# A spectrum's copy moved ahead of a projection block, the bias split moved to the start, and the last two gates cut in halves

## The chip, the cores and the metric

The kernel runs on all 8 cores of one Trainium2 chip, one batch element of 1024 tokens by 512 channels on each; the cores exchange nothing. The chip is two dies of four cores (0 to 3 and 4 to 7). The metric is the device time of the slowest core, in microseconds (us). Three runs of the kernel before gave 418.45, 419.11 and 419.25 us, so the median is 419.11. Differences under about 0.2% (0.8 us) can't be told from no change.

## The reference

```python
# x: (8, 1024, 512)
x = x + attn(layernorm(x))
x = x + ffn(layernorm(x))

def attn(u):                       # a gated long convolution
    up = u @ in_w + in_b           # 512 -> 1536 channels
    uc = causal_depthwise_conv3(up) + short_b
    x0, x1, v = split(uc)          # 512 channels each
    k = filter_mlp(position) * decay          # three sine layers, 64 wide
    vx = v * x1
    y = irfft(rfft(vx, 2048) * rfft(k, 2048))[:1024] + vx * filt_bias
    return (y * x0) @ out_w + out_b

def ffn(x):                        # 16 blocks of 128 hidden units, 4 chosen per token
    mask = top4(softmax(x @ router_w.T + router_b))
    h = relu((x @ w1.T + b1) where mask)
    return (h where mask) @ w2.T + b2
```

## The kernel before

The program is written engine by engine: each engine has its list of steps in the source's order, and semaphores tie the lists together. An engine runs its list strictly in order, so a step that waits holds all that stand behind it. Nothing is scheduled by a planner.

**First part, the filter and the projections.** Tokens are normalized and transposed; `in_w` is split in two 16-bit parts, and TensorE projects the twelve blocks of 128 channels in the order of `ORDER` (`project(s)`, three matmuls for each product, L349 to L351). ScalarE takes each block out of PSUM in two copies (`evacuate(s)`, L681 and L689) and VectorE adds the two other taps of the short convolution (`short_conv(s)`, L937 and L940, which count `cv_2`). `evacuate(s)` waits for `cv_2` of s - 1, as it writes the buffer `up[s % 2]` that `short_conv(s - 2)` has read. A three-layer sine network makes the filter's taps: `take_layer(n)` on ScalarE (L664), `filter_step(n, i)` on VectorE, `sine(n)` on ScalarE.

**The transform.** The real Fourier transform of length 2048 is a `butterfly(tr)` on VectorE (19 steps) and then dense matmuls with cosines and sines: `forward(n)` (L433), four of them for each of four halves (filter channels in halves, then signal channels in halves). Each `forward(n)` writes two banks of PSUM, in turn the pairs 0 and 6 (`pair_bank`). For the filter, `take_k(n)` on ScalarE (L709) copies the two banks to `spec_k` and counts `k_ev`; `forward(n)` waits for `k_ev` of n - 1, that is for the copy that freed its banks two steps earlier. For the signal, `multiply(i)` on VectorE (L1033), `combine(i)` on GpSimd (L1355, L1356), `high_y(i)` on ScalarE (L719) and `low_y(i)` on VectorE (L1121) make the product's 16-bit parts. `transpose_vx(h, r)` (L407) and `take_vx(h, r)` (L703) turn the signal for its transform.

**The way back.** `inverse(i)` on TensorE, `take_iv(i)` on ScalarE (L724), `inverse_butterfly(h)` on VectorE (L1180 to L1207) and `gate(g)` (L1148), which multiplies channel group g of the convolution by `x0` for all 1024 tokens at once. Groups 0 and 1 follow the first inverse butterfly, groups 2 and 3 the second. The output projection sums over the four groups: `out_bias(n)` (L525), a matmul with the bias row in two 16-bit parts in `ob_16`, then `out_part(n, g)` (L530) for each token tile n of 128. `op_mm` counts finished tiles. Rows of `ob_16` come from `out_b`, a piece of `nyq_k` at partitions 64 to 96 that two small DMAs of ScalarE's queue fill (L742): ScalarE makes the upper part (L770), VectorE subtracts it to make the lower (L1139).

**The second part** (residual, norm, router, then 32 blocks of the feed-forward layer) starts with the first finished tile: `residual` (L1223), `norm_h` (L1232), `transpose_h` (L544), `mlp_in` and `mlp_out` (L349 to L351) and `add_block` (L1288).

TensorE's order around the gates, which the change leaves as it is apart from one wait:

```python
out_chunk(0, range(GH)); ...; out_chunk(1, range(GH))
for n in range(NTT):
    pe.wait_ge(g_d, NG - 1)
    out_part(n, NG - 2)
for n in range(NTT):
    pe.wait_ge(g_d, NG)
    out_part(n, NG - 1)
out_chunk(1, range(GH, NG - 1))
```

Here NG is 4, GH is 2, NTT is 4 (tiles in half of the tokens) and NT is 8.

Of the kernel before, what the change touches and what calls it, by code (L numbers as in the profile page):

```python
# [17 lines left out]
ALU = mybir.AluOpType  # L18
# [30 lines left out]
def build(nc, a, out):  # L49
    ctx = ExitStack()  # L50
    with ctx:
# [292 lines left out]
        def _(pe):  # L344
# [247 lines left out]
            def out_chunk(m, groups):  # L592
                for g in groups:
                    pe.wait_ge(g_d, g + 1)
                    for n in range(m * NTT, (m + 1) * NTT):
                        out_part(n, g)
# [46 lines left out]
        def _(act):  # L643
# [111 lines left out]
            fn(spare[:, 2:3], eps[:, :], ACT.Sqrt)  # L755
            take_layer(1)
            root(slice(HALF, NT), tables["meanvar"], tables["std"], ag_d, sd_d)
            fn(spare[:, 3:4], eps[:, :], ACT.Sin)
# [9 lines left out]
            split_inw(3)  # L768
            act.wait_ge(ob_in, 32)
            fn(ob_16, out_b, ACT.Copy, scale=SW).then_inc(ob_h, 1)  # L770
            sine(2)
# [5 lines left out]
            complete_inverse()  # L777
            split_inw(4)
            act.wait_ge(inw_l, 4)
            evacuate(2)  # L780
            take_k(0)
            evacuate(3)
# [73 lines left out]
        def _(dve):  # L856
# [224 lines left out]
            for t in range(HALF, NT):  # L1081
                split_x(t)
            for i in range(5):
                filter_step(2, i)
# [51 lines left out]
            for i in range(NPAIR, 2 * NPAIR):  # L1136
                low_y(i)
            dve.wait_ge(ob_h, 1)
            stt(ob_16[32:33, :], out_b[32:33, :], SW, ob_16[32:33, :], ALU.mult, ALU.subtract).then_inc(ob_l, 1)  # L1139

            def gate(g):

                h, gi = divmod(g, GH)
                dve.wait_ge(ib_d, NDI * (h + 1))
                dve.wait_ge(cv_2, NJ if h else NJ - NG + g + 1)
                if g == 0:
                    dve.wait_ge(pt_d, 2 * NPAIR)
                stt(gated[h][:, gi, :].rearrange("p (j q) -> p j q", j=NT), yconv[:, :, gi, :], 1.0 / L,  # L1148
                    x0[:, g, :].rearrange("p (j q) -> p j q", j=NT), ALU.mult, ALU.mult).then_inc(g_d, 1)

# [58 lines left out]
            for h in range(NHALF):  # L1209
                inverse_butterfly(h)  # L1210
                for g in range(GH * h, GH * h + GH):
                    gate(g)
                if h == 0:
                    for s in (10, 11):
# [128 lines left out]
        def _(pool):  # L1343
# [35 lines left out]
            for i in range(2 * NPAIR):  # L1379
                combine(i)  # L1380
            pool.wait_ge(g_d, NG)
            for i in range(EARLY_W):
# [119 lines left out]
```

## Time and profile before

| | before |
|---|---|
| median of three runs | 419.11 us (418.45 to 419.25) |
| the profiled execution, its device time | 419.5 us |
| its slowest core, first to last instruction | 417.9 us (core 5) |
| its other cores | 416.7, 416.2, 389.0, 387.5, 417.6, 387.9, 387.9 us (cores 0 to 4, 6, 7) |
| granted TensorE clock, mean | 0.918 to 0.923 on cores 0, 1, 4, 5; 0.996 to 1.000 on cores 2, 3, 6, 7 |
| busy time of core 5 | TensorE 390.9 us (94%), VectorE 311.4 (75%), ScalarE 160.9 (39%), GpSimd 80.3 (19%) |

The profile shows one execution. Times in the views run from the first instruction of the core that is shown, so the same step stands up to 1.5 us apart on two cores. A row of the timeline gives start and length, the engine, the line, the operation with what it writes and reads, its shapes and count, and in brackets how long the engine had been idle before it and who released it. The granted clock is a share of 2.4 GHz. An fp32 matmul leaves two records. The device time stands 1.6 us above the slowest span.

### The profile page before, as it was taken

The numbers are of one execution on the slowest core, as the hardware profiler recorded it, in microseconds if no ns is written. First come the engines' busy times: TensorE is split into PE (matmuls) and PEld (weight loads), VectorE is DVE, ScalarE is ACT, GpSimd is POOL, SyncE is SP. The second block draws the span as 40 slices with busy tenths as digits, with TensorE's granted clock in tenths as the row PEclk, the third lists the DMA queues.
The fourth block names the chain that finished last, engine by engine and source line by source line (L and its number), as shares of the span: only waits on it lengthen the run. The fifth ranks groups of instructions, "written<-read, shape, count | busy, mean of one in ns | idle before, by whom it ended". The sixth has DMA issues, their size and how long they took to land.

```text
span 417.9 us, 5780 instructions; the slowest of 8 cores (387.5 to 417.9 us)
## 1 busy us (share of the span) xinstructions
PE 390.9 (94%) x1820; PEld 209.6 (50%) x1820; DVE 311.4 (75%) x495; ACT 160.9 (39%) x199; POOL 80.3 (19%) x51
## 2 busy tenths in 40 slices
PE   1679989999999999997999999999999999999995
PEld 0433466566868885842466444444444444444441
DVE  3978999999796999997477775756556446456667
ACT  2886442515405353550244564564421221222220
POOL 0005100000057760001660444335200000000000
PEclk9999999999999999998888888888888888899999
DMA  7993300000000040292701132210000200000002
GB/s 195 335 293 140 100 0 2 0 2 0 2 1 0 2 152 4 99 218 66 183 21 52 51 100 80 73 51 2 0 2 1 103 0 0 2 1 1 2 0 100
DMA packets 15017, 25.43 MB, mean 61 GB/s; under 512 B 1798, under 2 KB 6022, under 8 KB 14988
## 3 DMA queue, kind: packets, MB, share of 16 engines
q1 hardware_dynamic: 14688, 24.94, 19.8%
q8 instruction: 15, 0.25, 0.3%
q10 hardware_dynamic: 300, 0.13, 0.1%
q14 instruction: 14, 0.11, 0.1%
HBM read 22.96 MB, written 2.10 MB: 60 GB/s over the span
## 4 chain that ended last, share of the span: by engine, by line
PE 70%; DVE 18%; issue 8%; DMA 2%; ACT 2%; DVEq 1%; SPq 0%; ACTq 0%
PE ps L349 18%; PE ps L350 18%; PE ps L351 18%; PE ps L433 9%; PE ps L530 4%; DMA x_sb<-in_x 2%; DVE xres L1288 1%; DVE x L937 1%; DVE prod_even L1033 1%; DVE prod_odd L1033 1%; PE ps L398 1%; PE ps L544 1%; DVE y_parts L1121 1%; DVE stats L884 1%; PE ps L407 1%
## 5 line engine op out<-in xcount | busy, mean ns | idle before, releaser
L1288 DVE SCALAR_TENSOR_TENSOR xres<-ps,pick,xres 128x512 f32<-128x512 f32 x128 | 86.9, 743 | 0.0
L1274 DVE TENSOR_TENSOR hid_lo<-relu,hid_hi 128x512 f16<-128x512 f32 x32 | 22.2, 692 | 69.9 <-ACT hid_hi L826 69.7
L823 ACT ACTIVATE relu<-ps,b 128x512 f32<-128x512 f32 x32 | 22.0, 688 | 115.1 <-PE ps L351 115.1
L433 PE MATMUL ps<-z,fwd 128*128 128x256 f32 x256 | 56.6, 380 | 1.9 <-ACT spec_k L709 1.9
L350 PE MATMUL ps<-ht_lo,w_hi 128*128 128x512 f16 (+1 forms) x136 | 55.6, 409 | 0.0
L349 PE MATMUL ps<-ht_hi,w_hi 128*128 128x512 f16 (+1 forms) x136 | 55.6, 409 | 0.0
L351 PE MATMUL ps<-ht_hi,w_lo 128*128 128x512 f16 (+1 forms) x136 | 55.6, 409 | 0.0
L349 PE MATMUL ps<-w_hi,hid_hi 128*128 128x512 f16 x128 | 53.5, 418 | 0.6 <-DVE xres L1288 0.6
L351 PE MATMUL ps<-w_hi,hid_lo 128*128 128x512 f16 x128 | 53.6, 418 | 0.0
L350 PE MATMUL ps<-w_lo,hid_hi 128*128 128x512 f16 x128 | 53.5, 418 | 0.0
L433 PEld LDWEIGHTS ps<-z,fwd 128*128 128x128 f32 x256 | 48.2, 190 | 9.7 <-issue 3.1
L1361 POOL TENSOR_TENSOR w_lo<-wst,w_hi 128x1024 f16<-128x1024 f32 x16 | 33.9, 2127 | 91.1 <-ACT w_hi L734 48.8
L349 PE MATMUL ps<-xt_hi,inw_hi 128*128 128x512 f16 x96 | 36.4, 379 | 1.1 <-DVE xt_lo L929 1.1
L351 PE MATMUL ps<-xt_hi,inw_lo 128*128 128x512 f16 x96 | 36.4, 379 | 0.0
L350 PE MATMUL ps<-xt_lo,inw_hi 128*128 128x512 f16 x96 | 36.4, 379 | 0.0
L530 PE MATMUL ps<-ow,gated 128*128 128x512 f32 x64 | 32.9, 672 | 3.1 <-DVE gated L1148 3.1
L681 ACT ACTIVATE up<-ps,consts 128x1024 f32<-128x1024 f32 x12 | 13.4, 1113 | 38.5 <-DVE acc_v L940 19.8
L1355 POOL TENSOR_TENSOR y<-prod_even,prod_even 128x512 f32<-128x512 f32 x4 | 8.7, 2182 | 80.8 <-DVE prod_even L1037 78.0
L349 PEld LDWEIGHTS ps<-w_hi,hid_hi 128*128 128x128 f16 x128 | 13.5, 105 | 20.6 <-issue 16.8
L530 PEld LDWEIGHTS ps<-ow,gated 128*128 128x128 f32 x64 | 13.4, 214 | 20.7 <-issue 20.7
L351 PEld LDWEIGHTS ps<-ht_hi,w_lo 128*128 128x128 f16 x136 | 14.5, 106 | 17.8 <-issue 14.0
L350 PEld LDWEIGHTS ps<-ht_lo,w_hi 128*128 128x128 f16 x136 | 14.4, 106 | 17.3 <-issue 13.5
(185 smaller groups left out, 586.3 us busy)
## 6 DMA issues: line engine op xcount, KB each, us to landing
wst<-in_w1t SPq DMA_DIRECT2D x8, 512.0 KB, 4.3
wst<-in_w2t SPq DMA_DIRECT2D x8, 512.0 KB, 4.5
inw_f<-in_in_w SPq DMA_DIRECT2D x3, 1024.0 KB, 10.4
x_sb<-in_x SPq DMA_DIRECT2D x8, 256.0 KB, 8.7
decay<-in_decay SPq DMA_DIRECT2D x1, 2048.0 KB, 24.4
xres<-in_x SPq DMA_DIRECT2D x8, 256.0 KB, 5.5
out<-xres SPq DMA_DIRECT2D x8, 256.0 KB, 2.3
ow<-in_out_w SPq DMA_DIRECT2D x1, 1024.0 KB, 5.5
```

Source lines behind the costliest of these rows:

```text
L349: mm(o, s[0], m[0], start=start, stop=False)
L350: mm(o, s[0], m[1], start=False, stop=False)
L351: return mm(o, s[1], m[0], start=False, stop=stop)
L433: last = mm(o, fwd[:, at, :], z[tr % 2][:, pos, src, :], start=src == 0, stop=src == 1)
L530: last = mm(bank(OP_BANK[n]), gated[h][:, gi, n * P:(n + 1) * P], ow[:, g, :], start=False, stop=g == NG - 1)
L681: fn(up[s % 2][:, :], src, ACT.Identity, bias=in_b[:, j:j + 1], scale=1.0 / SW)
L823: fn(relu[n % 2][:, :], bank(B_HID[n % 3]), ACT.Relu, bias=b1[:, n % NE:n % NE + 1]).then_inc(h_r, 1)
L1033: last = tt(prod(i)[k][:, :, :, :], x, spec, ALU.mult)
L1274: tt(hid_lo[n % NHB][:, :], relu[n % 2][:, :], hid_hi[n % NHB][:, :], ALU.subtract).then_inc(h_l, 1)
L1288: stt(x1, bank(B_ACC + t), pick[m][:, t * NE + e:t * NE + e + 1], x1, ALU.mult, ALU.add).then_inc(o_d, 1)
L1355: tt(to[:, :, 0, :], kr[:, :, 0, :], ki[:, :, 1, :], ALU.subtract)
L1361: tt(lo, staged(i), hi, ALU.subtract).then_inc(w_l, 1)
```

## The change

It has three parts. First, `take_k(0)` on ScalarE goes ahead of the wait for the weights' lower part and of `evacuate(2)`, the third projection block's; it stood between `evacuate(2)` and `evacuate(3)`. Second, the two steps that make `ob_16` move: ScalarE's copy from behind `split_inw(3)` to behind `take_layer(1)`, ahead of the second `root`; VectorE's subtraction from behind `low_y` (7), ahead of the first inverse butterfly, to behind `split_x` and ahead of `filter_step(2, 0)`. Third, gates 2 and 3 are done as four steps of half the tokens each: groups 2 and 3 for tiles 0 to 3, then groups 2 and 3 for tiles 4 to 7. TensorE's `out_chunk` for the second half of the tokens and GpSimd's first `split_w` wait for counts of `g_d` that are higher by two.

```diff
@@ out_chunk
-                    pe.wait_ge(g_d, g + 1)
+                    pe.wait_ge(g_d, g + 1 + (GH if m and g >= GH else 0))
@@ scalar
             take_layer(1)
+            act.wait_ge(ob_in, 32)
+            fn(ob_16, out_b, ACT.Copy, scale=SW).then_inc(ob_h, 1)
             root(slice(HALF, NT), tables["meanvar"], tables["std"], ag_d, sd_d)
...
             split_inw(3)
-            act.wait_ge(ob_in, 32)
-            fn(ob_16, out_b, ACT.Copy, scale=SW).then_inc(ob_h, 1)
             sine(2)
...
             split_inw(4)
+            take_k(0)
             act.wait_ge(inw_l, 4)
             evacuate(2)
-            take_k(0)
             evacuate(3)
@@ vector
             for t in range(HALF, NT):
                 split_x(t)
+            dve.wait_ge(ob_h, 1)
+            stt(ob_16[32:33, :], out_b[32:33, :], SW, ob_16[32:33, :], ALU.mult, ALU.subtract).then_inc(ob_l, 1)
             for i in range(5):
                 filter_step(2, i)
...
                 low_y(i)
-            dve.wait_ge(ob_h, 1)
-            stt(ob_16[32:33, :], out_b[32:33, :], SW, ob_16[32:33, :], ALU.mult, ALU.subtract).then_inc(ob_l, 1)
-
-            def gate(g):
+
+            def gate(g, js=slice(0, NT)):
...
-                stt(gated[h][:, gi, :].rearrange("p (j q) -> p j q", j=NT), yconv[:, :, gi, :], 1.0 / L,
-                    x0[:, g, :].rearrange("p (j q) -> p j q", j=NT), ALU.mult, ALU.mult).then_inc(g_d, 1)
+                stt(gated[h][:, gi, :].rearrange("p (j q) -> p j q", j=NT)[:, js, :], yconv[:, js, gi, :], 1.0 / L,
+                    x0[:, g, :].rearrange("p (j q) -> p j q", j=NT)[:, js, :], ALU.mult, ALU.mult).then_inc(g_d, 1)
...
                 inverse_butterfly(h)
-                for g in range(GH * h, GH * h + GH):
-                    gate(g)
-                if h == 0:
+                if h == 1:
+                    for js in (slice(0, NTT), slice(NTT, NT)):
+                        for g in range(GH, NG):
+                            gate(g, js)
+                else:
+                    for g in range(GH):
+                        gate(g)
                     for s in (10, 11):
                         short_conv(s)
@@ gpsimd
-            pool.wait_ge(g_d, NG)
+            pool.wait_ge(g_d, NG + GH)
```

## Rows read from the trace of the kernel before

**Rows 1.** Spans and mean granted TensorE clock of three cores.
```profile
core 4: 417.6 us, clock 0.920
core 5: 417.9 us, clock 0.918
core 6: 387.9 us, clock 0.996
```

**Rows 2.** Stretches of core 4: busy time and count by engine, granted clock, DMA.
```profile
57.00:63.00 6.00, 4.14 (x20) 3.36 (x19) 5.79 (x5) 4.93 (x5) 0.00 (x0) 1.00 0.00 0
192.00:205.00 13.00, 9.95 (x20) 4.07 (x19) 7.25 (x11) 2.26 (x3) 7.79 (x4) 0.87 0.29 78
206.00:367.00 161.00, 160.87 (x727) 72.98 (x726) 100.99 (x185) 60.91 (x82) 35.91 (x20) 0.81 0.12 40
368.00:400.00 32.00, 32.00 (x150) 14.54 (x149) 19.98 (x30) 8.59 (x13) 0.00 (x0) 1.00 0.00 1
```

**Rows 3.** Chain of work that ended last, core 5, shares by engine.
```profile
PE 70%; DVE 18%; issue 8%; DMA 2%; ACT 2%; DVEq 1%; SPq 0%; ACTq 0%
```

**Rows 4.** Timeline of VectorE, core 5, 160 to 161 us.
```profile
160.07 0.69 DVE L1139 SCALAR_TENSOR_TENSOR ob<-nyq_k,ob 1x512 f16<-1x512 f32 x1
160.79 0.69 DVE L1180 TENSOR_TENSOR e_t<-iv 128x512 f32<-128x512 f32 x1
```

**Rows 5.** The same chain in order of time: start, length, what; 194 to 209 us.
```profile
194.11 1.24 DVE gated L1148
```

**Rows 6.** Timeline of TensorE, core 5, 51 to 108 us.
```profile
51.93 7.11 PE L433 MATMUL ps<-z,fwd 128*128 128x256 f32 x32
60.90 7.14 PE L433 MATMUL ps<-z,fwd 128*128 128x256 f32 x32 [1.85 <-ACT spec_k L709]
...
105.89 1.04 PE L407 MATMUL ps<-consts,vx 128*128 128x128 f32 x8
```

**Rows 7.** Timeline of ScalarE, core 5, 57 to 64 us.
```profile
57.52 1.11 ACT L681 ACTIVATE up<-ps,consts 128x1024 f32<-128x1024 f32 x1 [7.44 <-DVE acc_v L940]
...
59.62 1.02 ACT L709 ACTIVATE spec_k<-ps 128x1024 f32<-128x1024 f32 x1
60.53 1.12 ACT L681 ACTIVATE up<-ps,consts 128x1024 f32<-128x1024 f32 x1
...
62.61 1.05 ACT L709 ACTIVATE spec_k<-ps 128x1024 f32<-128x1024 f32 x1
```

**Rows 8.** Timeline of VectorE, core 5, 58 to 110 us.
```profile
58.72 1.28 DVE L940 SCALAR_TENSOR_TENSOR acc_v<-up,consts,acc_v 128x1022 f32<-128x1022 f32 x1
...
103.57 1.23 DVE L947 TENSOR_TENSOR vx<-acc_v,acc_x 128x1024 f32<-128x1024 f32 x1
...
109.72 0.96 DVE L984 TENSOR_TENSOR t_m<-xs 128x768 f32<-128x768 f32 x1 [1.83 <-ACT xs L703]
```

**Rows 9.** Timeline of VectorE, core 5, 27 to 31 us.
```profile
30.41 0.43 DVE L908 TENSOR_SCALAR f_n<-f_a 128x512 f32<-128x512 f32 x1 [0.85 <-ACT f_a L664]
```

**Rows 10.** Timeline of ScalarE, core 5, 2 to 33 us.
```profile
2.89 0.72 ACTq L742 DMA_DIRECT2D nyq_k<-in_out_b  x2
...
21.54 0.30 ACT L649 ACTIVATE std<-meanvar,eps 128x4 f32<-128x4 f32 x1 [1.54 <-DVE meanvar L866]
...
32.22 0.63 ACT L770 ACTIVATE ob<-nyq_k 33x512 f16<-33x512 f32 x1
```

**Rows 11.** Issues of DMAs: KB of one, median us from issue to landing.
```profile
b<-in_b ACTq DMA_DIRECT2D x1, 8.0 KB, 6.5
```

**Rows 12.** Timeline of TensorE around the last gates, core 5.
```profile
195.49 14.21 PE L530 MATMUL ps<-ow,gated 128*128 128x512 f32 x24 [3.06 <-DVE gated L1148]
```

**Rows 13.** The stretch around the last gates, core 5.
```profile
192.00:205.00 13.00, 9.94 (x17) 4.05 (x17) 5.95 (x10) 2.26 (x3) 8.32 (x4) 0.74 0.37 89
```

**Rows 14.** Timeline of TensorE, core 6, 206 to 208 us.
```profile
206.85 1.08 PE L544 MATMUL ps<-consts,xn 128*128 128x128 f32 x8 [0.51 <-DVE xn L1232]
```

**Rows 15.** A stretch of core 6 near its start, columns as in rows 2.
```profile
20.00:22.00 2.00, 2.00 (x6) 0.71 (x5) 1.59 (x7) 0.12 (x1) 0.00 (x0) 0.50 0.92 259
```

## Prediction

> **What bounds the kernel now.** I read the cores first. Four of them (0, 1, 4, 5) end near 417 us and four near 388 [rows 1], so the time is that of a core whose TensorE clock was held back. The stretches of core 4 show where: 0.81 from 206 to 367 us, 1.00 after that, and a mean of 0.87 from 192 to 205 us [rows 2]. Core 6 has neither. Next the chain: TensorE holds 70% of it, VectorE 18% [rows 3]. In order of time VectorE's share lies in three places: the start, 44 to 58 us (the first butterfly), and 135 to 195 us, where VectorE works almost without a pause from the fifth multiplication past the inverse butterflies [rows 4] to the third gate [rows 5]. From the gate on it is TensorE to the end. So there are three kinds of gain: TensorE's waits before 107 us, VectorE's work from 135 to 195 us, and the hand-over at the gate. All three parts of the change aim at one of them.
>
> **Part A, `take_k(0)` ahead of `evacuate(2)`.** TensorE stands idle for 1.85 us until 60.90, waiting for ScalarE's L709 [rows 6]: `forward(2)` writes the banks that `take_k(0)` must empty. The copy starts at 59.62 only, as it stands behind `evacuate(2)`, which started at 57.52, when the first short convolution was done [rows 7]. `forward(0)` and `forward(1)` are 7.11 us together [rows 6], so the first ends near 51.93 + 3.55 = 55.5 and the moved copy runs from about 55.6 to 56.7. That lies in ScalarE's idle time, which lasts to 57.52, with 0.8 us to spare; `evacuate(2)` and the short convolution behind it stay where they are. The moved copy waits for nothing new that ends later, and issues no DMA. `forward(2)` can then follow at once, at 59.05.
>
> What is late next: `forward(3)` needs `take_k(1)`, which stays behind `evacuate(3)`. That one waits for the second short convolution, whose second half ends at 58.72 + 1.28 = 60.00 [rows 8], so it starts at 60.10 in place of 60.53, and `take_k(1)` at 62.18 in place of 62.61 [rows 7], ending at 63.23. TensorE started 0.26 us after the copy's end before (59.62 + 1.02 = 60.64 against 60.90), so `forward(3)` starts at 63.49. Before it started at 60.90 + 3.57 = 64.47. Gain 0.98 us, not 1.85; a new stall of about 0.9 us should show ahead of `forward(3)`.
>
> Does it last? TensorE has no further idle time up to the transposes at 105.89 [rows 6]. The nearest bound on the way is VectorE, which is busy from 44 to 108 us and doesn't get earlier: its last product of the signal ends at 103.57 + 1.23 = 104.80 [rows 8], and the transposes that need it would start at 105.89 - 0.98 = 104.91. That just fits. Behind the transposes VectorE waits 1.83 us for ScalarE's L703 before its last forward butterfly, at 109.72 [rows 8], so all of the 0.98 reaches it. From there the chain passes between the engines and moves as a whole: 0.97 us, with bounds 0 (should VectorE's product stand in the way after all) and 1.85.
>
> **Part B, the bias operand.** VectorE's L1139 ran at 160.07, and the inverse butterfly began at 160.79 [rows 4]. This is in the stretch where VectorE is the chain, and the inverse butterfly's other inputs were there, so the 0.72 us go. The same instruction, 0.69 us, now stands ahead of `filter_step(2, 0)`. There VectorE waited 0.85 us, from 29.56 to 30.41, for ScalarE's L664 [rows 9]. The step fits: 29.6 to 30.3. Without this cover it would cost 0.69 us on the filter's chain. ScalarE's 0.63 us [rows 10] leave a place behind which ScalarE waits for VectorE anyway (L668 follows `filter_step(2, 4)`), so nothing is won there. They go into ScalarE's idle 1.54 us from 20.00 to the start of L649 at 21.54 [rows 10], of which 0.9 us stay free. The new wait there is for the two small DMAs, issued at 2.89 [rows 10]. Behind it stand the second root, and so norms, transposes and the projection. Their landing isn't shown. The bounds are 3.6 us (their issue) and 32.22, where the copy ran without a wait; the DMA issued just before them on the same queue took 6.5 us [rows 11], so I take about 9 to 10 us and a cost of nothing. B is 0.72 us, with bounds 0 and 0.8.
>
> **Part C, half gates.** Gate 2 ran from 194.11 to 195.35, and TensorE started at 195.49 [rows 5, 12]. A two-input step of 128x512 takes 0.69 us (L1180, [rows 4]). The first tiles' matmuls need the first half only, so they start 1.24 - 0.69 = 0.55 us earlier. The other halves end 0.60 us apart, and each four matmuls of fp32 take over 3.4 us, so TensorE waits for no other. The two extra instructions cost about 0.13 us in all and lie under those matmuls; GpSimd's `split_w` starts by that much later against its surroundings, and nothing waits for it so early. C is 0.55 us, with bounds 0.4 and 0.6.
>
> **The clock after the gap.** The three make 0.97 + 0.72 + 0.55 = 2.24 us. TensorE comes to the gate at 192.43 and is idle 3.06 us [rows 12]. Its arrival moves with A alone (it is busy without a gap from 107 on), so the idle time shrinks by 0.72 + 0.55 to 1.79 us. On cores 0, 1, 4 and 5 the granted clock fell to half (1.2 GHz) around this gap: the mean of 0.87 over 13 us on core 4 is a loss of 1.7 us [rows 2], the 0.74 on core 5 one of 3.4 [rows 13]. Cores 2, 3, 6 and 7 had the same gap and kept 2.4 GHz. The nearest row for a gap of 1.8 us is the 1.85 us at 59 us, between fp32 matmuls as here: the clock stayed at 1.00 [rows 2], and so it did on all eight cores. So I expect no fall. Not all of it is gained: on core 6, which had none, TensorE then waited 0.51 us for the first normalized tile [rows 14]. Core 4 gains 1.7 - 0.5 = 1.2, core 5 gains 2.9.
>
> The Trainium skill ("TensorE: Matmul & The Clock Gate", "Why this matters for your kernels") likewise warns that an idle gap between bursts of matmuls can send the clock back to 1.2 GHz; here it did so on four cores of eight, so rows, not the rule, set the chance.
>
> **The sum.** Core 4: 417.6 - 2.24 - 1.2 = 414.2 us. Core 5: 417.9 - 2.24 - 2.9 = 412.8. Core 4 is then the slowest. The device time stood 1.6 us above the span (419.5 against 417.9), which gives 415.8 for an execution like the profiled one; the median of the runs is 0.4 us below that one, so 415.4, and I say 415.5.
>
> **The rivals.** (1) The clock still falls, on one slow core at least. For it: the fall on cores 0 and 4 came after the matmuls had begun again, and gap lengths alone didn't decide it. Against: the row at 57 to 63 us. Then only the 2.24 us are gained: 419.1 - 2.2 = 416.9, or 416.6 if it is core 4 alone. Chance 0.18.
> (2) A's gain is lost at VectorE's product at 104.80, for which the margin is 0.1 us. It costs up to 0.97: 416.4. Chance 0.06.
> (3) Slower: the bias rows land late. ScalarE holds the second root until they are there; each us after 20.9 us (21.54 less the copy's 0.63) delays everything. It eats the gain of 3.6 us at a landing of 24.5, and from about 25.4 on the kernel is slower by over 0.2%; at the bound of 32.2 it would be 415.5 + 11.3 = 426.8. Against it: the row of 6.5 us. Chance 0.03.
> (4) The stretch at 0.81 changes with the gap. It began 9 to 10 us after TensorE had resumed and lasted 161 us and a little more on all four cores. Each us of it does 0.81 us of work [rows 2], so costs 0.19 us. If it began at the projection's start near 176, 25 to 30 us earlier, it would cost 4.8 to 5.7 us: 420 to 421. Chance 0.06, spread over faster (0.01), same (0.02) and slower (0.03).
> By the Trainium skill's rule on the limiter (same page, "Part 1") 0.81 takes the whole die once three of its cores run dense matmuls, and holds while the load lasts. The trace disagrees on both counts: two cores of each die were spared, and the clock came back at 367 us, 40 us before the matmuls ended. Held to the end it would cost 39 x 0.19 = 7.4 us: 423. Its chance is 0.01 of the 0.06.
> (5) The stretch at 0.81 doesn't come at all, as the four cores with it are just those whose clock fell at the gap. That would leave spans like core 6's: 387.9 - 2.2 + 1.6 = 387. Against it: cores 6 and 7 fell to half near 20 us [rows 15] without it, and two of four pairs of cores may match by chance. Chance 0.05.
> (6) No part has any effect that can be measured: 419.1. Chance 0.02.
>
> **How the numbers follow.** The forecast of 415.5 has the rest, 0.60. Its own spread is 414.0 to 416.2 (A at its upper bound gives 414.6, the spread of the runs 0.4 us either way, core 5 instead of core 4 another 0.4). Cases 1 and 2 reach to 417.3 with that spread, and 417.6 if both come in part. The range of 413.8 to 417.6 holds those 0.84; cases 3 to 6 are left out. Faster by over 0.2% (a measurement of this kernel tells about that much from no change) is 0.60 + 0.18 + 0.06 + 0.05 + 0.01 = 0.90; within it 0.02 + 0.02 = 0.04; slower 0.03 + 0.03 = 0.06.
>
> **What would show it.** A: L709 at about 55.6 us, no idle time ahead of `forward(2)`, 0.9 us ahead of `forward(3)`, and VectorE's wait before its fourth butterfly shorter by 1 us. B: the inverse butterfly right behind L1121, an unchanged start of L908 near 30.4 and of L649 near 21.5. C: four L1148 of 0.69 us and TensorE's L530 0.14 us behind the first. Clock: 1.00 from 192 to 203 us on all cores, an idle gap of 1.8 us, and a new wait of 0.5 us ahead of the first L544. It is wrong if ScalarE's wait for the bias rows shows, if the clock falls at the shorter gap, or if the stretch at 0.81 has another length.

## The result, and the profile after

The profiled execution of the changed kernel took 387.99 us of device time; the three others 387.97, 415.81 and 453.15. Four runs of the kernel before, beside them, took 418.45, 419.11, 419.25 and 454.0. The ratio is 0.926 (95% interval 0.922 to 0.930): 31 us less, where 3.6 were forecast and the range ended at 413.8. The runs near 453 occur with either kernel, one die at a lower clock still; they are left out where times are compared, but their pairs of cores are in the counts below (without all runs above 425 us the kernel before has 80 of 88 held pairs on C1, 48 of 76 on C2 and 46 of 64 on C3, which changes no reading). The run of 415.81 belongs to the matter: there cores 6 and 7 ended at 414.3 and 414.1 us with mean clocks of 0.928 and 0.925, as four cores had in the kernel before (0.918 to 0.923), and the other six at 386.1 to 386.6.

Spans and mean granted clocks of the cores after:

```profile
core 0: 386.4 us, clock 0.994
core 1: 386.4 us, clock 0.997
core 2: 386.2 us, clock 0.999
core 3: 385.4 us, clock 1.000
core 4: 386.3 us, clock 1.000
core 5: 385.7 us, clock 0.997
core 6: 386.0 us, clock 1.000
core 7: 385.9 us, clock 0.993
```

All eight are where only four had been (387.5 to 389.0, 388.1 us on the mean), and 2.0 us further down on the mean. The stretches of [rows 2] on core 0 after (us, then busy time and count of TensorE, its weight loads, VectorE, ScalarE, GpSimd, then granted clock, DMA share, GB/s):

```profile
192.00:205.00 13.00, 10.54 (x24) 4.48 (x24) 9.00 (x19) 2.56 (x4) 8.41 (x5) 1.00 0.43 118
206.00:367.00 161.00, 160.51 (x858) 77.72 (x857) 120.10 (x206) 67.88 (x94) 35.02 (x20) 1.00 0.11 37
```

In 206 to 367 us TensorE has 858 records in place of 727 at the same busy time: the 0.81 is gone, and with it most of the 31 us. Where the change itself works, most steps lie as forecast. TensorE of core 0:

```profile
52.01 10.56 PE L433 MATMUL ps<-z,fwd 128*128 128x256 f32 x48
63.56 2.61 PE L433 MATMUL ps<-z,fwd 128*128 128x256 f32 x11 [0.98 <-ACT spec_k L709]
...
106.52 1.07 PE L407 MATMUL ps<-consts,vx 128*128 128x128 f32 x8 [0.33 <-ACT spec_k L709]
...
193.38 10.54 PE L530 MATMUL ps<-ow,gated 128*128 128x512 f32 x24 [1.69 <-DVE gated L1148]
...
205.10 1.08 PE L544 MATMUL ps<-consts,xn 128*128 128x128 f32 x8 [1.19 <-DVE xn L1236]
```

Three `forward` run without a pause, where 1.85 us lay ahead of the third [rows 6]; 0.98 us stand ahead of the fourth instead. The gap at the third gate is 1.69 us, where it was 3.06 [rows 12]. The last row is the wait for the first normalized tile, 1.19 us, where core 6 had 0.51 [rows 14]. ScalarE and VectorE of core 0:

```profile
19.60 0.63 ACT L758 ACTIVATE ob<-nyq_k 33x512 f16<-33x512 f32 x1
21.72 0.30 ACT L649 ACTIVATE std<-meanvar,eps 128x4 f32<-128x4 f32 x1 [1.49 <-DVE meanvar L866]
...
55.77 1.02 ACT L709 ACTIVATE spec_k<-ps 128x1024 f32<-128x1024 f32 x1 [5.50 <-PE ps L433]
57.60 1.11 ACT L681 ACTIVATE up<-ps,consts 128x1024 f32<-128x1024 f32 x1 [0.81 <-DVE acc_v L940]
```

```profile
29.76 0.69 DVE L1084 SCALAR_TENSOR_TENSOR ob<-nyq_k,ob 1x512 f16<-1x512 f32 x1
30.48 0.43 DVE L908 TENSOR_SCALAR f_n<-f_a 128x512 f32<-128x512 f32 x1
...
108.94 0.96 DVE L984 TENSOR_TENSOR t_m<-xs 128x768 f32<-128x768 f32 x1 [0.96 <-ACT xs L703]
...
159.22 0.68 DVE L1180 TENSOR_TENSOR e_t<-iv 128x512 f32<-128x512 f32 x1
...
192.54 2.50 DVE L1148 SCALAR_TENSOR_TENSOR gated<-yconv,x 128x512 f32<-128x512 f32 x4 [0.17 <-DVE yconv L1207]
```

The moved copy fills ScalarE's idle time and `evacuate(2)` still follows (57.60, it was 57.52 in [rows 7]); the bias steps are covered, L649 and L908 hardly move [rows 9, 10]; the fourth butterfly starts 0.78 us earlier and waits 0.96 us, it was 1.83 [rows 8]; the inverse butterfly starts at 159.22, it was 160.79 [rows 4]; the four half gates take 2.50 us together.

### The profile page after: what moved, and what is told of

Its sections match the earlier page's. It is cut to its first block, busy times and chain, and to the rows that moved or that the text cites. A ratio compares the mean times of both kernels' runs of the same rounds, so it can differ in the third digit from the quotient of the medians.

```text
span 386.4 us, 5786 instructions; the slowest of 8 cores (385.4 to 386.4 us)
## 1 busy us (share of the span) xinstructions
PE 361.5 (94%) x1820; PEld 201.2 (52%) x1820; DVE 315.6 (82%) x497; ACT 160.5 (42%) x199; POOL 80.4 (21%) x51
## 4 chain that ended last, share of the span: by engine, by line
PE 63%; DVE 21%; issue 9%; DMA 3%; SPq 1%; ACT 1%; DVEq 1%; ACTq 0%
PE ps L349 17%; PE ps L350 17%; PE ps L351 17%; PE ps L433 9%; DMA x_sb<-in_x 3%; PE ps L530 1%; DVE xres L1292 1%; DVE x L937 1%; DVE prod_even L1033 1%; SPq L290 1%; DVE prod_odd L1033 1%; PE ps L398 1%; DVE y_parts L1123 1%; DVE xt_lo L929 1%; PE ps L407 1%
## 5 line engine op out<-in xcount | busy, mean ns | idle before, releaser
L1278 DVE TENSOR_TENSOR hid_lo<-relu,hid_hi 128x512 f16<-128x512 f32 x32 | 24.7, 772 | 40.9 <-ACT hid_hi L826 40.7
L351 PE MATMUL ps<-ht_hi,w_lo 128*128 128x512 f16 (+1 forms) x136 | 49.8, 366 | 0.0
L350 PE MATMUL ps<-ht_lo,w_hi 128*128 128x512 f16 (+1 forms) x136 | 49.8, 366 | 0.0
L349 PE MATMUL ps<-ht_hi,w_hi 128*128 128x512 f16 (+1 forms) x136 | 49.8, 366 | 0.0
L349 PE MATMUL ps<-w_hi,hid_hi 128*128 128x512 f16 x128 | 48.5, 379 | 0.6 <-DVE xres L1292 0.6
L351 PE MATMUL ps<-w_hi,hid_lo 128*128 128x512 f16 x128 | 48.5, 379 | 0.0
L350 PE MATMUL ps<-w_lo,hid_hi 128*128 128x512 f16 x128 | 48.5, 379 | 0.0
L530 PE MATMUL ps<-ow,gated 128*128 128x512 f32 x64 | 28.4, 597 | 1.7 <-DVE gated L1148 1.7
L826 ACT ACTIVATE hid_hi<-relu 128x512 f16<-128x512 f32 x32 | 20.1, 630 | 4.5
L351 PEld LDWEIGHTS ps<-ht_hi,w_lo 128*128 128x128 f16 x136 | 13.3, 98 | 14.3
```

The costliest lines, as they stand in the source:

```text
L349: mm(o, s[0], m[0], start=start, stop=False)
L350: mm(o, s[0], m[1], start=False, stop=False)
L351: return mm(o, s[1], m[0], start=False, stop=stop)
L530: last = mm(bank(OP_BANK[n]), gated[h][:, gi, n * P:(n + 1) * P], ow[:, g, :], start=False, stop=g == NG - 1)
L826: fn(hid_hi[n % NHB][:, :], relu[n % 2][:, :], ACT.Copy).then_inc(h_h, 1)
L1278: tt(hid_lo[n % NHB][:, :], relu[n % 2][:, :], hid_hi[n % NHB][:, :], ALU.subtract).then_inc(h_l, 1)
```

## The experiments

**What is told apart.** Theory 1: the stretch at 0.81 answers to TensorE's gap at the third gate, and comes less often as that gap gets shorter. Theory 2: it belongs to the chip and the execution, and the four free pairs of the profiled execution are chance. Theory 3: what counts is the fall to 1.2 GHz behind the gap. Theory 4: it is the order near 60 us (part A).

**How it is counted.** In every run, of every kernel, cores were held at 0.81 only in neighbouring pairs (0 and 1, 2 and 3, 4 and 5, 6 and 7), never one without the other. A pair is called held when both mean clocks are under 0.97. Each run gives four pairs, so shares of held pairs say more than times: the time is that of the slowest of eight cores, and one held pair costs it all. Four chips came up, here C1 to C4; which one gave the result isn't on record. By the 419 us of the kernel before it is of the kind of C1 and C3. The kernel before gave on C1 84 of 92 and later 39 of 40 held pairs (medians 419.1 and 419.5 us), on C2 62 of 92 (414.2), on C3 50 of 68 (419.2), on C4 25 of 28 (413.9). It never gave one run in which all cores were free.

### The changed kernel again, one part alone, and the gap cut in two (C1)

**The changed kernel, unaltered.**

> The changed kernel once more, several runs of it and of the kernel before side by side, to see how often cores are held at 0.81. Theory G (the gap): TensorE's wait of 3.06 us at the third gate lets the clock fall to 1.2 GHz on some cores, and the step back up is what brings the 0.81 stretch; the change cut the gap to 1.7 us. G expects most runs of this kernel at 386 to 389 us with all eight clocks at 0.99 or more, and every run of the kernel before at 417 us or more. Theory L (luck): the stretch at 0.81 comes and goes by a state of the chip that the kernel does not touch, and the two kernels differ by the 2.2 us of the three parts alone. L expects both kernels to show runs near 388 and runs near 416, in like shares, and the change to be worth 2.2 us between runs with equal clocks.

Held pairs 1 of 24. Five runs at 387.93 to 388.52 us, one at 415.18; ratio 0.927 (0.926 to 0.928). It is not chance: theory 2 has to explain 1 of 24 beside 84 of 92 on the same chip. (The three runs of the result under 450 us add 1 of 12.)

**Part A alone** (the two lines of `take_k(0)` in the diff).

> The kernel before with part A alone (take_k(0) ahead of evacuate(2)). TensorE reaches the third gate 0.9 us earlier and so does VectorE, so the gap stays about 3.06 us. Under G the clocks of the kernel before stay: about 418.2 us (419.1 less 0.9), cores in pairs at 0.92. Under L a share of the runs is at 389 with all clocks near 1.00. Both expect spans of cores at full clock of 387.0 (387.9 less 0.9).

Held pairs 43 of 48, 418.37 us, ratio 0.999 (0.997 to 1.000). Cores that weren't held ended at 387.8 us on the mean, those of the kernel before at 388.6: A gives its 0.8 to 0.9 us and doesn't touch the hold, so theory 4 falls here. Core 4 of this kernel, TensorE and then stretches:

```profile
195.24 9.25 PE L530 MATMUL ps<-ow,gated 128*128 128x512 f32 x21 [3.06 <-DVE gated L1148]
```

```profile
194.00:204.00 10.00, 8.76 (x21) 4.01 (x22) 5.82 (x11) 2.56 (x4) 7.57 (x4) 1.00 0.41 110
206.00:364.00 158.00, 157.65 (x720) 71.74 (x720) 99.25 (x180) 60.91 (x82) 35.93 (x20) 0.81 0.12 39
```

The clock never fell behind the gap (1.00 from 194 to 204 us) and the core was held all the same, as were cores 2 and 5, which didn't fall there either. So a fall to 1.2 GHz isn't needed.

**The kernel before, with the gap cut in two.** TensorE's last four matmuls ahead of the gates are kept back until VectorE is nearly done:

```diff
-            out_chunk(1, range(GH))
+            out_chunk(1, range(GH - 1))
+            pe.wait_ge(ib_d, NDI + 15)
+            out_chunk(1, range(GH - 1, GH))
```

> The kernel before, with TensorE's wait at the third gate cut in two: ahead of the last four matmuls of the projection that it does first, it waits for a late step of the inverse butterfly (the count after L1198). The whole work and the third gate's time stay, the one gap of 3.06 us becomes one of about 2.0 and one of about 1.0 us. G expects no fall of the clock there, no stretch at 0.81 in most runs, and 389 to 390 us. L expects the same shares as for the kernel before, and the same times.

Held pairs 5 of 24. Nothing of the change is in it; only the idle time is dealt out otherwise, 2.10 and 0.70 us on core 1:

```profile
191.48 3.67 PE L530 MATMUL ps<-ow,gated 128*128 128x512 f32 x8 [2.10 <-DVE o_t L1200]
195.85 4.53 PE L530 MATMUL ps<-ow,gated 128*128 128x512 f32 x10 [0.70 <-DVE gated L1150]
```

Core 0 fell to half and was not held (0.88 on the mean, then 1.00):

```profile
186.00:200.00 14.00, 11.89 (x24) 4.86 (x23) 9.79 (x16) 2.26 (x3) 3.83 (x2) 0.88 0.24 73
206.00:367.00 161.00, 160.51 (x860) 78.23 (x860) 119.91 (x207) 68.19 (x94) 35.91 (x20) 1.00 0.11 37
```

So a fall isn't enough either, and theory 3 is out. By time this kernel seems a failure: one run of 389.82 us, five of 417.2 to 418.3. Four pairs at about 1 in 5 each are enough to spoil most runs.

**The changed kernel with its gates late.** Two additions of VectorE, of 0.6 us each, ahead of the half gates restore the gap and leave all three parts in:

```diff
                 inverse_butterfly(h)
                 if h == 1:
+                    dve.wait_ge(ib_d, 2 * NDI)
+                    for i in range(2):
+                        tt(e_t[:, 2 * i:2 * i + 2, :], o_t[:, 12:14, :], o_t[:, 14:16, :], ALU.add)
```

> The changed kernel with two extra additions of 128x512 on VectorE between the second inverse butterfly and the third gate, into memory that nobody reads again; they make the gates 1.3 us later, so the gap is again about 3.0 us. At full clock it costs 1.3 us: 387.3 span, 389.3 us. G expects more than that: the clock falls to 1.2 GHz at the gap on some cores and the stretch at 0.81 is back, 415 to 419 us in most runs. L expects 389.3 wherever the changed kernel has 388.

Held pairs 41 of 48, 418.85 us, ratio 0.999 (0.997 to 1.001). This is the strongest single run of the study: 1.1 us more idle time at one place bring 30 us back. TensorE and stretches of core 0:

```profile
195.48 4.94 PE L530 MATMUL ps<-ow,gated 128*128 128x512 f32 x7 [2.81 <-DVE gated L1148]
```

```profile
192.00:205.00 13.00, 10.19 (x21) 4.14 (x20) 7.79 (x16) 2.26 (x3) 7.66 (x4) 0.87 0.34 86
206.00:364.00 158.00, 157.87 (x717) 71.66 (x716) 98.61 (x180) 60.90 (x82) 35.90 (x20) 0.81 0.12 41
```

### A gap between, a gap that is filled, a gap elsewhere (C1)

**Part B alone** (the bias operand's two steps moved).

> The kernel before with part B alone (the two steps that make the bias operand at the start). TensorE's arrival stays and the gate comes 0.7 us earlier, so the gap is 2.3 us. Spans at full clock 387.2 (387.9 less 0.7). Theory G (the length of the gap decides how many pairs of cores are held at 0.81): fewer pairs than the nine in ten of the kernel before and of the copy alone, more than the one in five at 2.1 us; with four pairs on the chip still most runs at 416 to 418. A rival S: only removing the gap's last 0.5 us by half gates matters, so pairs are held as before, nine in ten.

The gap is 2.21 us, and 13 of 32 pairs were held; one run of eight was free, 389.24 us, the others 416.8 to 418.3. It lies between, as a cause by degrees would have it. Its cores that weren't held end at 387.3 us, 1.3 earlier than before, more than the 0.72 of the moved step. But some of these cores fell to half at the gate. Among cores whose mean clock is 0.998 or more, which didn't fall, it is 386.9 (16 cores) against 387.5 (6 cores): 0.6 us, near the 0.72.

**The kernel before, with zeros in the gap.** 32 matmuls of 16-bit zeros, 128x128 times 128x128, are added onto a bank of PSUM that is open, ahead of the wait; they change no value (the buffer of zeros and its fill aren't shown):

```diff
             out_chunk(1, range(GH))
+            for i in range(32):
+                mm(bank(OP_BANK[NT - 1])[:, 0:P], zero16[:, :], zero16[:, :], start=False, stop=False)
```

> The kernel before with 32 matmuls of zeros by zeros (128x128, 16 bit, added to a bank that is being summed, so they change nothing) in TensorE's gap at the third gate. They fill about 2 to 3 us of it. Two mechanisms for the stretch at 0.81 come apart here. Theory F (the fall): TensorE's idle time makes the clock fall to 1.2 GHz and its return brings 0.81; with TensorE busy there is no fall and no stretch at 0.81: 389 to 390 us, and most runs all at full clock. Theory P (the step in load): what counts is that the array's load drops and comes back; multiplying zeros is hardly a load, so pairs are held as in the kernel before, 417 to 419 us, though the clock doesn't fall to 1.2 GHz at the gap.

Core 2, TensorE and stretches:

```profile
192.64 1.95 PE L613 MATMUL ps<-zero 128*128 128x128 f16 x32
195.85 4.53 PE L532 MATMUL ps<-ow,gated 128*128 128x512 f32 x10 [1.26 <-DVE gated L1152]
```

```profile
192.00:205.00 13.00, 11.73 (x56) 6.03 (x55) 8.64 (x16) 2.56 (x4) 7.95 (x4) 1.00 0.27 82
206.00:364.00 158.00, 157.56 (x718) 71.43 (x717) 99.15 (x179) 60.91 (x82) 35.90 (x20) 0.81 0.13 40
```

No core of the traced execution fell to 1.2 GHz around the gate, yet 17 of 32 pairs were held (417.19 us; ratio 0.994, 0.992 to 0.996). The zeros kept the clock up, and halved the share of held pairs without ending it. With 1.26 us idle theory 1 would have a count near zero; so it isn't the idle time alone. One reading is that work on zeros counts for less than work on data; the Trainium skill ("TensorE: Matmul & The Clock Gate", "Why this matters for your kernels") says that zero data alone never trips the limiter, which fits it; no run here filled the gap with real data.

**The changed kernel with a gap elsewhere.** TensorE waits for a later step of a signal butterfly ahead of `project(9)`:

```diff
+            pe.wait_ge(bf_d, 4 * ND - 4)
             project(9)
```

> The changed kernel with a wait of about 3 us put at another place: ahead of project(9) near 118 us TensorE waits for a late step of the fourth forward butterfly. It costs up to 3 us at full clock (spans 387 to 389.5). If any gap of 3 us brings the stretch at 0.81, pairs are held in most runs, from about 10 us after it: 415 us and more. If the place counts (the gap just ahead of the denser feed-forward part), pairs are held as rarely as in the changed kernel, one in ten, and the clock falls to 1.2 GHz on some cores near 120 us all the same.

Core 0, TensorE and its stretch:

```profile
119.73 0.38 PE L349 MATMUL ps<-xt_hi,inw_hi 128*128 128x512 f16 x1 [2.33 <-DVE z L1005]
```

```profile
118.00:130.00 12.00, 10.27 (x40) 5.88 (x41) 6.84 (x10) 4.14 (x4) 8.86 (x4) 0.86 0.01 2
```

Held pairs 1 of 24, 392.34 us. At the third gate 2.2 us gave 13 of 32; here 2.3 us, with a fall to half behind them, gave 1 of 24, no more than without them. So the place matters as well as the length.

**The changed kernel with its gap cut in two** (the same wait as above).

> The changed kernel with its gap of 1.67 us cut in two by a wait for a late step of the inverse butterfly ahead of the last four matmuls, so that about 1.3 and 0.4 us are left; no work is added. Theory G expects still fewer held pairs than the changed kernel (one in ten): all or nearly all runs at 388 us. Against it: the median stays, 388.0 to 388.5, and one run in three or so is at 415.

```profile
188.92 3.67 PE L530 MATMUL ps<-ow,gated 128*128 128x512 f32 x8 [1.26 <-DVE o_t L1200]
192.75 7.53 PE L530 MATMUL ps<-ow,gated 128*128 128x512 f32 x17 [0.16 <-DVE gated L1150]
```

Held pairs 0 of 16; 388.16 to 388.43 us, beside 387.93 to 388.52 for the free runs of the changed kernel. It is no faster where no core is held (386.2 against 386.3 us on the mean), and 0 of 16 can't be told from 1 of 24. On C1 the shares now stand in the gap's order, with the one exception of the zeros:

| kernel | idle time at the third gate | held pairs |
|---|---|---|
| before; part A alone | 3.05 us | 123 of 132; 43 of 48 |
| changed, gates late | 2.81 | 41 of 48 |
| part B alone | 2.21 | 13 of 32 |
| before, gap in two | 2.10 + 0.70 | 5 of 24 |
| changed; changed, other gap | 1.67 | 1 of 24; 1 of 24 |
| changed, gap in two | 1.26 + 0.16 | 0 of 16 |

### Another chip (C2), where the kernel before takes 414 us

**Part C alone** (the half gates).

> The kernel before with part C alone (gates 2 and 3 in halves). The gate's first half ends 0.55 us earlier, TensorE arrives as before: a gap of 2.5 us. Spans at full clock about 388.0 (0.6 less than the kernel before on the same core). Theory G, by the shares so far (2.2 us: 13 of 32 pairs held, 2.8 us: 41 of 48): about 60% of the pairs held, nearly every run at 416 to 418. If half gates alone explained the result, no pair would be held and the median would be 389.

Held pairs 30 of 52, 414.31 us, one free run of 390.54; its free cores end at 388.45 us, 0.55 earlier than before (389.0). That is the cost put on C, but by luck: among cores that didn't fall (clock 0.998 or more) it is 388.2 (14 cores) against 388.0 (11 cores), so C alone gained nothing there, and the 0.55 comes from fewer long falls. And the hold here began at 66 us and ended at 225 to 226.

**Parts B and C, without A.**

> Parts B and C together without A (the copy stays behind evacuate(2)). TensorE arrives at the gate as in the kernel before and finds the gate 1.27 us earlier: a gap of 1.8 us, but everything 0.8 us later than in the changed kernel. Theory G: pairs held as rarely as in the changed kernel (one in ten), median 388.9 (the changed kernel's 388.2 and 0.75). If all three parts were needed, most runs would be at 417.

Held pairs 33 of 48, 414.34 us, ratio 1.000 (0.999 to 1.002). A clear miss for theory 1 as it stood: where cores are free the gap at the gate is 1.68 us, and the held ones have none at all, as their TensorE comes late to the gate and finds it open. TensorE of core 2, which was free, at the gate:

```profile
194.19 6.25 PE L530 MATMUL ps<-ow,gated 128*128 128x512 f32 x14 [1.68 <-DVE gated L1148]
```

Core 0, which was held, TensorE and stretches:

```profile
61.54 7.77 PE L433 MATMUL ps<-z,fwd 128*128 128x256 f32 x32 [1.86 <-ACT spec_k L709]
```

```profile
62.00:65.00 3.00, 3.00 (x15) 2.64 (x15) 2.51 (x3) 2.30 (x3) 0.00 (x0) 1.00 0.01 3
67.00:224.00 157.00, 156.79 (x666) 99.95 (x665) 121.83 (x156) 51.27 (x50) 34.77 (x20) 0.81 0.14 41
228.00:380.00 152.00, 151.52 (x812) 73.90 (x811) 114.30 (x202) 65.71 (x91) 36.01 (x20) 1.00 0.13 39
```

The hold is the same thing at another place: 0.81, 160 us long, and it comes 4 to 5 us after TensorE resumed behind another gap, the 1.86 us ahead of `forward(2)`, which is the one that part A removes. That made theory 5: each long gap in dense fp32 work can bring it, and the chip decides at which.

**The changed kernel, with a gap in the feed-forward layer.** Four additions of VectorE behind `add_block(7)`, for which TensorE waits after `mlp_out(7)` (TensorE's side is shown):

```diff
                 mlp_out(n)
+                if n == 7:
+                    pe.wait_ge(late, 1)
```

> The changed kernel with a gap of about 3 us put into the dense feed-forward part: behind mlp_out(7) TensorE waits for four extra additions that VectorE does behind add_block(7), near 250 us. At full clock it costs the gap, about 3 us: 391.3 us. If a gap of 3 us ahead of 16-bit matmuls that then run on brings the stretch at 0.81, most pairs are held from a few us behind it, with times of 410 to 420 us by how long they are held. If only the gap at the gate does, one pair in ten is held and the median is 391.3. A fall to 1.2 GHz near 252 us on some cores is expected by both.

```profile
267.44 1.09 PE L544 MATMUL ps<-consts,xn 128*128 128x128 f32 x4 [6.31 <-DVE e_t L1338]
```

```profile
268.00:272.00 4.00, 4.00 (x12) 1.63 (x11) 0.69 (x1) 0.60 (x1) 0.00 (x0) 0.50 0.00 0
```

The gap came out at 6.3 us, twice what was aimed at. It was followed by half clock and by no hold: 0 of 20, 398.36 us. So not each long gap brings it; the length alone isn't the cause even on one chip.

**The changed kernel with its gap in two, on this chip.**

> The changed kernel with its gap cut in two, once more, since four runs are few to tell none in sixteen from one in ten: theory G expects at most one or two of the pairs held, a median of 388.3 us, and the kernel before on the same chip again at 419 with nine pairs in ten held.

Held pairs 0 of 20, 388.65 to 389.65 us, ratio 0.939 (0.937 to 0.941) where parts B and C alone gave 1.000. These two kernels with A have 0 of 40 here, the two without A 63 of 100 and the kernel before 62 of 92. What else these kernels differ in lies behind 66 us, where the hold begins. On C2 it is therefore A that frees the cores. The unaltered changed kernel didn't run here.

### A third chip (C3), of the first kind, and a fourth (C4)

**Part A alone; B and C without A; the changed kernel, all on C3.**

> Part A alone, again. Theory T (two places): a pair of cores is held at 0.81 for some 160 us, beginning a few us after a gap of TensorE, and chips differ in which gap does it: the 1.85 us ahead of forward(2) (kernel before at 414 us) or the 3.06 us at the third gate (kernel before at 419 us). A cuts the first to 0.9 us and leaves the second. So T expects, on a chip where the kernel before takes 414 us, hardly any held pair and about 389.5 us if the second gap doesn't do it there, or 418 with the stretch from 205 us if it does; on a chip where it takes 419 us, 418.3 as before. If A has no part in it: 413 on a chip of the first kind.

> Parts B and C without A, again. T expects 414 us with the stretch from 66 us on a chip where the kernel before takes 414, and on one where it takes 419 few held pairs and about 389 us.

> The changed kernel on the same chip: under T both gaps are short, so one pair in ten or fewer is held and the median is 388 to 389 us on either kind of chip.

A alone: 31 of 52 held, 418.52 us, ratio 0.999 (0.996 to 1.001), from 204 to 366 us. B and C: 0 of 20, 389.1 us, ratio 0.929 (0.927 to 0.931). Changed: 0 of 20, 388.43 us, ratio 0.927 (0.925 to 0.929). Core 0 of the kernel with B and C, TensorE and a stretch:

```profile
193.71 8.82 PE L530 MATMUL ps<-ow,gated 128*128 128x512 f32 x20 [1.67 <-DVE gated L1148]
```

```profile
206.00:364.00 158.00, 157.51 (x845) 76.51 (x844) 118.13 (x203) 67.26 (x93) 35.31 (x20) 1.00 0.12 38
```

On C3 the parts' roles are those of C1: the gap at the gate decides, A gives 0.7 us (389.1 against 388.4) and no more.

**The changed kernel with `forward(2)` late**, on C3 and on C4. It puts a longer gap where A had taken one away:

```diff
                 pe.wait_ge(bf_d, ND * tr + READY[p])
+                if n == 2:
+                    pe.wait_ge(cv_1, 3)
```

> The changed kernel with a wait put back ahead of forward(2): TensorE waits there for the first half of the third short convolution, so the gap is about 2.3 us in place of none, and the one ahead of forward(3) is gone. At full clock it costs 1.3 us (389.7 us). T expects on a chip where the kernel before takes 414: held pairs in most runs from 67 us on, 413 to 415 us; on one where it takes 419: 389.7 us and few held pairs. If the gap there has no part in it, 389.7 us on both.

> The changed kernel with a gap of 2.3 us put back ahead of forward(2). Theory T: where the kernel before takes 414 us, held pairs in most runs from 67 us on, 413 to 415 us; where it takes 419 us, 391.3 us and few held pairs.

On C3 1 of 20 pairs (391.27 us; one run of 416.14) with 2.31 us ahead of `forward(2)`: that place doesn't count on this kind of chip. On C4 7 of 16, with runs of 391.64, 415.27, 416.24 and 417.36 us; five of the seven end 23 to 26 us above the free cores, as the holds from 66 us do on C2, one ends 20 and one 27 us above them.

**Part A alone on C4.**

> Part A alone. Theory T (a chip's kind decides which of two gaps brings the stretch at 0.81): where the kernel before takes 414 us, no or few held pairs from 66 us, and either 389.5 us or, if the long gap at the gate then does it, 418 us from 205 us. Where it takes 419 us: 418.3.

Held pairs 12 of 24 beside 25 of 28 for the kernel before, 412.34 us. The hold began at 34 us, ahead of everything that the change touches in TensorE's order. Core 2, TensorE and stretches:

```profile
24.50 1.96 PE L371 MATMUL ps<-consts,xn 128*128 128x128 f32 x16 [1.80 <-DVE xn L893]
29.05 1.08 PE L362 MATMUL ps<-f_h,fw 64*64 64x512 f32 x4 [1.30 <-ACT f_h L668]
```

```profile
20.00:33.00 13.00, 9.90 (x52) 4.90 (x53) 10.22 (x26) 9.38 (x15) 0.00 (x0) 1.00 1.01 337
35.00:193.00 158.00, 157.64 (x667) 101.96 (x668) 129.44 (x166) 54.93 (x54) 35.22 (x21) 0.81 0.05 18
196.00:380.00 184.00, 183.35 (x936) 90.14 (x933) 138.42 (x237) 77.16 (x103) 44.34 (x24) 1.00 0.19 59
```

On this core TensorE has no wait at the third gate, since it comes there late, so nothing can be said of a second hold. The free cores 0, 1, 4 and 5 did wait there, 3.04 to 3.05 us, and had 1.00 from 206 to 364 us: on this chip that gap held none of them. Which early wait leads to the hold from 34 us isn't settled; A moves nothing ahead of it.

The spans tell more of 12 of 24 beside 25 of 28. On C2 the held pairs of the kernel before end in two groups (runs above 425 us left out), 5 at 409.8 to 410.2 us and 43 at 411.4 to 412.8; the traced holds from 66 us end at 411.3 to 413.1, those from 34 us at 409.3 to 409.8. On C4 the kernel before has 8 pairs at 408.0 to 409.9 us and 17 at 411.1 to 412.7, A alone 10 at 409.0 to 410.5 and 2 at 411.1. So on C4 too A seems to take away most of the later holds (17 of 28 pairs before, 2 of 24 with A) and to leave the early ones (8 of 28, 10 of 24). That is read from spans; of the kernel before no trace shows it on C2 or C4.

**What is shown, and what isn't.** Shown, on chips of the kind of the result: what TensorE does at the third gate decides how often pairs of cores are held from about 205 us on (on C3 B and C take the hold away without A; on C1 two additions ahead of the gates bring it back, and a wait that only cuts the gap takes most of it away without B and C). Shown too: a fall to half is neither needed nor enough. Open: what the chip reads in such a gap, since zeros halved the hold only and gaps of 2.3 us elsewhere and of 6.3 us (on C2) brought next to none; why chips differ in the place; and whether the changed kernel stays free on a chip of the kind of C4, where A alone left the hold from 34 us.

## Why the prediction was wrong

**Part A** came as worked out: L709 at 55.77 us (55.6 forecast), 0.98 us ahead of `forward(3)` (0.9), no pause ahead of `forward(2)`. VectorE's product didn't stand in the way: the transposes start at 105.13 us without a wait. The 0.33 us ahead of the second eight, at 106.52, are a wait for ScalarE's copy that the kernel before has as well (0.39 us on core 5). Alone A gave 0.8 us on C1 and 1.0 on C3 (0.8 among cores that didn't fall), for 0.97.

**Part B** came, the cover held on both engines and the bias rows were there in time. Alone it gave 0.6 us on C1 on cores that didn't fall, for 0.72.

**Part C** came at its place: TensorE starts 0.15 us behind the first half gate (192.54 + 0.69 = 193.23 against 193.38). What it gained was used up 10 us later, as the next paragraphs show.

**The sum at full clock** was 2.24 us. Cores that weren't held went from 388.60 to 386.26 us on C1 and from 388.87 to 386.34 on C3, 2.3 and 2.5 us, which looks right and is so by luck. These means have in them cores of the kernel before that fell to half at the gate. Among cores whose mean clock is 0.998 or more it is 387.5 to 386.3 on C1 (6 and 40 cores) and 387.8 to 386.3 on C3 (11 and 32): 1.2 and 1.5 us. **The clock behind the gap** was right: no fall around the gate on a core of the profiled execution.

**One step was mis-sized**, the wait for the first normalized tile: 0.5 us forecast, 1.19 found. The 2.24 us less 1.19 - 0.51 = 0.68 are 1.56, near the 1.2 and 1.5 measured. C had been costed with "GpSimd's `split_w` starts by that much later against its surroundings, and nothing waits for it so early". Something did. VectorE, core 0 after, and GpSimd, whose four steps of 2.1 us end at 203.64:

```profile
202.09 1.57 DVE L875 SCALAR_TENSOR_TENSOR newton<-meanvar,rstd 128x2 f32<-128x2 f32 x1
```

```profile
195.24 8.40 POOL L1365 TENSOR_TENSOR w_lo<-wst,w_hi 128x1024 f16<-128x1024 f32 x4 [41.57 <-DVE gated L1148]
```

The same two on core 6 before:

```profile
204.51 0.90 DVE L875 SCALAR_TENSOR_TENSOR newton<-meanvar,rstd 128x2 f32<-128x2 f32 x1
```

```profile
197.00 8.39 POOL L1361 TENSOR_TENSOR w_lo<-wst,w_hi 128x1024 f16<-128x1024 f32 x4 [42.27 <-DVE gated L1148]
```

The VectorE step on two elements of each partition ends at 202.09 + 1.57 = 203.66, together with GpSimd's. Before it ended at 204.51 + 0.90 = 205.41 and GpSimd's steps at 197.00 + 8.39 = 205.39; on core 5, where it began at 207.19, after GpSimd had ended, it took 0.16. GpSimd's steps begin behind VectorE's last gate. TensorE now resumes behind the first half gate, 1.86 us ahead of them (193.38 and 195.24), where it had been 1.19 (195.81 and 197.00 on core 6). Those 0.67 us are what the VectorE step grew by: C's 0.55 and the 0.13 of its two extra instructions. That the one waits for the other is read from ends that coincide, on all eight cores after and on the four of the kernel before whose clock didn't fall at the gate; it wasn't tried.

**The step that failed** is in the sum: "Core 4: 417.6 - 2.24 - 1.2". It takes the 30 us by which core 4 stood above core 6 as fixed, less what the fall cost. The runs showed in its place that the stretch at 0.81 goes with the gap that B and C cut: held pairs fell from 84 of 92 to 1 of 24 on C1, and the median from 419.1 to 388.4 us. Case 5 had the mechanism and the number (387), and got 0.05, on two arguments. "Cores 6 and 7 fell to half near 20 us without it": true, but it speaks of the fall, and the fall isn't what brings the hold. "Two of four pairs of cores may match by chance": they matched in the fall, not by chance, as both follow the same gap; but the four cores that the fall had spared had the gap too, and the argument never asked of the gap itself. What all cores share was read as no cause, though a cause that works in many pairs and not in all can look so on one execution, here on two pairs of four. Case 4 had the gap change the stretch, but only its start.

The Trainium skill ("TensorE: Matmul & The Clock Gate", "Part 1") has the limiter hold while dense load lasts; the traced holds lasted 158 to 163 us and ended at 364 to 368 us on C1 and C3 and at 225 to 226 us on C2, amid unbroken load, so the trace disagrees there, as the prediction had noted of 367 us. The same part describes 13/16 as a third state beside full and half clock. That the runs bear out (held without a fall, a fall without being held), and read so, it would have weakened the first argument against case 5.

## What to carry to other kernels

Where some cores run at 0.81 for a stretch, don't carry that stretch into the sum as fixed: ask what TensorE did in the 4 to 10 us before it began, on the free cores too, and price the case that it goes. Then an idle gap in dense fp32 work can be worth ten times its length, and moving a few matmuls into its middle, which saves nothing by itself, is the cheapest thing to try: in the kernel before it took the held pairs from 84 of 92 to 5 of 24. In the changed kernel it is cheap insurance and no more: no held pair in 36 on two chips, at 388 to 390 us, where the kernel without it had 1 in 44. Count held pairs over several runs and more than one chip, and don't go by the time of the slowest core, which hides a cause that is three quarters gone (5 of 24 pairs left five runs of six at 417 to 418 us). And compare cores with the same clock: a mean over cores that fell and cores that didn't made 1.2 to 1.5 us look like the forecast 2.24.

## What the runs showed of the hardware

- The stretch at 0.81 comes to neighbouring pairs of cores as one, lasts 158 to 163 us wherever it starts (34, 66 or 203 to 206 us), and ends by itself under load. By the spans of held and free cores of one execution it costs 417.6 - 387.9 = 29.7 us behind the gate [rows 1] (28 on the mean over C1), some 25 from 66 us (412.0 against 387.0 for B and C on C2) and 21 from 34 us (409.8 against 388.8 for A on C4).
- The place depends on the chip: 203 to 206 us on C1 and C3, 66 on C2 (C alone, B and C), 34 on C4 (A alone). So a part that is worth 0.7 us on one chip (A on C3) goes with 25 us on another (C2). A core that is held early comes late to the third gate and has no gap there.
- With matmuls on zeros in a gap of 3 us the granted clock fell to half on none of eight cores of the traced execution (before: on four), and 17 of 32 pairs were still held.
- Half clock followed gaps of 2.1 to 2.2 us too (two cores with the gap in two, four of part B alone), not only those of 3 us; behind the 1.7 us of the changed kernel it came on none of 24 cores in three traces.
- A VectorE step of 0.16 us took up to 1.57 us beside GpSimd's work and ended 0.01 to 0.02 us behind it, on all eight cores of the changed kernel.
